# The GRU one step behind the LSTM, its candidate behind the next step's gates I and G, and propagation behind reset's and update's input products

### What is the reference?

```python
# LSTM step
a = xw_t + prev_h @ Wh
i, f, o = sigmoid(a[:, :H]), sigmoid(a[:, H:2*H]), sigmoid(a[:, 2*H:3*H]); g = tanh(a[:, 3*H:])
next_c = f * prev_c + i * g
next_h = o * tanh(next_c)
...
# GRU step on x_t = x + LSTM output
z = sigmoid([x_t, h] @ Wz + bz);  r = sigmoid([x_t, h] @ Wr + br)
h_cand = tanh([x_t, r * h] @ Wh + bh)
h_new = (1 - z) * h + z * h_cand
h_next = tanh(h_new @ Wp + bp) if prop else h_new      # prop: every 4th step
```

### What was edited?

GRU_LATE moves from GRU_FIRST + 2 to GRU_FIRST + 1, so reset and update of GRU step g are made in the loop turn before the one they had, and its candidate and new state in the turn behind that, after the LSTM's gates I and G. Propagation follows reset's and update's input products of the next GRU step. VectorE, ScalarE and GpSimd are ordered to match, and each late wide group stands one turn earlier up to the skipped turns 20, 24 and 28.

```diff
-LATE_STEPS = (17, 18, 19, 20, 22, 23, 24, 26, 27, 28, 30, 31)
+LATE_STEPS = (17, 18, 19, 21, 22, 23, 25, 26, 27, 29, 30, 31)
...
-    GRU_LATE = GRU_FIRST + 2
+    GRU_LATE = GRU_FIRST + 1
...
+        def candidate_at(i):
+
+            return gru_at(i - 1)
+
         def propagated_at(i):
 
-            return [g for g in gru_at(i - 1) if gru_prop(g)]
+            return [g for g in candidate_at(i) if gru_prop(g)]
...
# TensorE
-            pe.wait_ge(wg_low, GRU_PIECES)
-            pe.wait_ge(gru_bias, 1)
-            gru_x_products(0, (R_, Z_))
             for i in range(GRU_LATE, STEPS + 1):
                 for _ in lstm_at(i):
                     lstm_h_products(i, (0, 1))
+                for g in candidate_at(i):
+                    gru_c(g)
+                for _ in lstm_at(i):
+                    lstm_h_products(i, (2, 3))
+                if i == GRU_LATE:
+                    pe.wait_ge(wg_low, GRU_PIECES)
+                    pe.wait_ge(gru_bias, 1)
+                for g in gru_at(i):
+                    gru_x_products(g, (R_, Z_))
+                for g in propagated_at(i):
+                    gru_p(g)
                 for g in gru_at(i):
                     gru_x_products(g, (C_,))
-                for g in propagated_at(i):
-                    gru_p(g)
-                for _ in lstm_at(i):
-                    lstm_h_products(i, (2, 3))
-                for g in gru_at(i):
                     gru_rz(g)
-                for g in gru_at(i + 1):
-                    gru_x_products(g, (R_, Z_))
-                for g in gru_at(i):
-                    gru_c(g)
                 lstm_late(i)
...
# ScalarE
-                for g in propagated_at(i):
-                    gru_p(g)
+                for g in candidate_at(i):
+                    gru_gate(C_, g, c_sum, cand_tanh, g + 1, back[:, 4:5])
                 for _ in lstm_at(i):
                     lstm_gate(i, 2)
                     lstm_gate(i, 3)
                     lstm_cell(i)
+                for g in propagated_at(i):
+                    gru_p(g)
+                if LSTM_ROUGH <= i + 1 < LSTM_STEPS:
+                    put_back(i + 1)
                 for g in gru_at(i):
                     gru_gate(R_, g, r_sum, r_tanh, g + 1, back_half[:, 4:5])
                     gru_gate(Z_, g, z_sum, z_tanh, g + 1, back_half[:, 4:5])
                     gru_za(g)
-                if LSTM_ROUGH <= i + 1 < LSTM_STEPS:
-                    put_back(i + 1)
-                for g in gru_at(i):
-                    gru_gate(C_, g, c_sum, cand_tanh, g + 1, back[:, 4:5])
...
# VectorE
                 for _ in lstm_at(i):
                     lstm_sum(i, 0)
                     lstm_sum(i, 1)
-                for g in propagated_at(i):
-                    gru_p_sum(g)
+                for g in candidate_at(i):
+                    gru_sum(C_, c_mm, c_sum, g + 1, gru_rough(g))
                 for _ in lstm_at(i):
                     lstm_u(i)
                     lstm_sum(i, 2)
-                for g in propagated_at(i):
-                    gru_propagate(g)
...
+                for g in candidate_at(i):
+                    gru_zc(g)
+                    gru_state(g)
                 for _ in lstm_at(i):
                     lstm_sum(i, 3)
                     lstm_v(i)
                     lstm_cell(i)
+                for g in propagated_at(i):
+                    gru_p_sum(g)
+                for _ in lstm_at(i):
+                    lstm_o(i)
+                for g in propagated_at(i):
+                    gru_propagate(g)
+                for _ in lstm_at(i):
+                    lstm_state(i)
...
                 for g in gru_at(i):
                     gru_sum(R_, r_mm, r_sum, g + 1, gru_rough(g))
-                for _ in lstm_at(i):
-                    lstm_o(i)
-                for g in gru_at(i):
+                    gru_rh(g)
                     gru_sum(Z_, z_mm, z_sum, g + 1, gru_rough(g))
-                    gru_rh(g)
-                for _ in lstm_at(i):
-                    lstm_state(i)
-                for g in gru_at(i):
-                    gru_zc(g)
-                    gru_sum(C_, c_mm, c_sum, g + 1, gru_rough(g))
-                    gru_state(g)
```

More of the change, by code:

```diff
@@ L991, in _ @@
             pool.wait_ge(x_scaled, X_CHUNKS + 1)
[L992 to L995, removed]
+            for i in range(GRU_FIRST, STEPS + 1):
+                for n in candidate_at(i):
                     make_keep(n)
+                    if n >= GRU_WARM:
+                        make_out(n)
                 if i < LSTM_STEPS:
@@ L999, in _ @@
                     split_x1(i - GRU_FIRST)
-                for n in gru_at(i):
-                    if n >= GRU_WARM:
-                        make_out(n)
+                if i in LATE_SPLITS:
+                    split_wide(LATE_SPLITS[i])
             def general_split(i, warm):
@@ L1424, in _ @@
                 weights_at(i)
[L1425 to L1428, removed]
             for i in range(GRU_LATE, STEPS + 1):
-                if i == LSTM_STEPS:
-                    lstm_gaps(h_lstm[:, (LSTM_STEPS - 1) % 2])
                 for _ in lstm_at(i):
@@ L1439, in _ @@
                     lstm_sum(i, 2)
-                for g in propagated_at(i):
-                    gru_propagate(g)
+                if i == GRU_LATE:
+                    gru_biases()
+                if i == GRU_LATE + 1:
+                    for n in H_STAGES:
+                        dve.wait_ge(stored[n], 16 * stage_total(n))
+                for g in candidate_at(i):
+                    gru_zc(g)
+                    gru_state(g)
                 for _ in lstm_at(i):
@@ L1445, in _ @@
                     lstm_cell(i)
+                for g in propagated_at(i):
[6 more added lines that the diff above has]
+                    lstm_state(i)
+                if i == LSTM_STEPS:
+                    lstm_gaps(h_lstm[:, (LSTM_STEPS - 1) % 2])
                 for g in gru_at(i):
                     gru_sum(R_, r_mm, r_sum, g + 1, gru_rough(g))
-                for _ in lstm_at(i):
-                    lstm_o(i)
-                for g in gru_at(i):
+                    gru_rh(g)
                     gru_sum(Z_, z_mm, z_sum, g + 1, gru_rough(g))
-                    gru_rh(g)
-                for _ in lstm_at(i):
-                    lstm_state(i)
-                for g in gru_at(i):
-                    gru_zc(g)
-                    gru_sum(C_, c_mm, c_sum, g + 1, gru_rough(g))
-                    gru_state(g)
                     if gru_prop(g) and p_biased(g) == g // CHUNK + 1:
```

### What did one profiled run look like?

One profiled execution on the slowest core, in us unless ns is written; L12 is line 12 of the kernel. 1 busy time (PEld: TensorE's weight loads), 2 busy tenths in 40 slices (PEclk: granted clock), 3 DMA queues, 4 the chain that ended last, 5 costly groups with the idle time before them and its releaser, 6 DMA issues.

```text
span 1140.5 us, 71105 instructions; the slowest of 8 cores (1129.7 to 1140.5 us)
## 1 busy us (share of the span) xinstructions
PE 1074.3 (94%) x32476; PEld 1063.2 (93%) x32476; DVE 822.7 (72%) x2299; ACT 557.2 (49%) x1507; POOL 241.6 (21%) x507
## 2 busy tenths in 40 slices
PE   2999999999999999999999999999999999999994
PEld 2999999999889999999999999999999999999994
DVE  6867435435666687887777777788877788877884
ACT  2575467544555444444444444444444444444441
POOL 1101011020111111122222222222222222222221
PEclk9999999999999999999999999999999999999997
DMA  8885333322112011101111111111111111111100
GB/s 273 272 259 160 95 90 90 94 78 58 32 49 68 22 51 33 31 24 41 32 42 41 32 41 32 42 32 41 42 32 41 32 41 33 41 41 32 32 14 14
DMA packets 54405, 72.82 MB, mean 64 GB/s; under 512 B 3536, under 2 KB 36304, under 8 KB 51664
## 3 DMA queue, kind: packets, MB, share of 16 engines
q1 hardware_dynamic: 54096, 68.19, 20.4%
HBM read 47.20 MB, written 20.97 MB: 60 GB/s over the span
## 4 chain that ended last, share of the span: by engine, by line
PE 89%; DVE 7%; issue 2%; ACT 1%; DMA 1%; SPq 0%; DVEq 0%
PE ps L551 70%; PE ps L573 19%; DVE pre L1241 1%; DVE piece_max L1098 1%; DVE g_both L1241 1%; DMA xs<-in_x 1%; DVE prop_parts L1383 1%; DVE prop_parts L1376 0%; DVE cell L1279 0%; DVE v_ L1274 0%; ACT g_both L786 0%; DVE largest L1164 0%; DVE arena L1142 0%; ACT gates L786 0%; DVE pow L1091 0%
## 5 line engine op out<-in xcount | busy, mean ns | idle before, releaser
L551 PE MATMUL ps<-h_parts,arena 128*128 128x64 f16 (+1 forms) x11968 | 380.1, 191 | 7.9 <-issue 5.9
L551 PEld LDWEIGHTS ps<-h_parts,arena 128*128 128x128 f16 x11968 | 360.8, 98 | 10.8 <-issue 9.2
L551 PE MATMUL ps<-x_parts,arena 128*128 128x64 f16 (+1 forms) x7872 | 258.1, 192 | 11.5 <-DVE g_both L1241 11.4
L551 PEld LDWEIGHTS ps<-x_parts,arena 128*128 128x128 f16 x7872 | 240.9, 98 | 13.8 <-issue 11.7
L786 ACT ACTIVATE gates<-pre,back_half 128x128 f32<-128x128 f32 x252 | 101.3, 402 | 251.0 <-DVE pre L1241 250.8
L1241 DVE TENSOR_REDUCE pre<-ps 128x128 f32<-128x384 f32 x336 | 179.7, 553 | 51.5 <-PE ps L551 50.7
L573 PE MATMUL ps<-g_both,arena 128*128 128x128 f16 x3328 | 192.2, 220 | 4.4 <-DVE arena L1142 2.1
L573 PEld LDWEIGHTS ps<-g_both,arena 128*128 128x128 f16 x3328 | 188.8, 99 | 5.1 <-issue 5.1
L1241 DVE TENSOR_REDUCE g_both<-ps 128x128 f32<-128x384 f32 (+1 forms) x286 | 153.6, 537 | 47.2 <-PE ps L551 41.2
L551 PE MATMUL ps<-g_parts,arena 128*128 128x64 f16 (+1 forms) x4592 | 149.1, 192 | 3.9 <-DVE g_parts L1358 3.6
L775 ACT ACTIVATE shared<-ps,bias_raw,x_sum_back 128x128 f32<-128x128 f32 x256 | 96.0, 460 | 106.6 <-PE ps L573 94.8
(11 more groups left out here) (124 smaller groups left out, 1013.6 us busy)
## 6 DMA issues: line engine op xcount, KB each, us to landing
shared<-kept_store SPq DMA_DIRECT2D x104, 256.0 KB, 2.8
kept_store<-shared SPq DMA_DIRECT2D x64, 256.0 KB, 2.8
arena<-in_weights SPq DMA_DIRECT2D x15, 1024.0 KB, 16.3
xs<-in_x SPq DMA_DIRECT2D x4, 1024.0 KB, 21.5
out<-shared SPq DMA_DIRECT2D x16, 256.0 KB, 2.1
h_raw<-in_h SPq DMA_DIRECT2D x1, 2.0 KB, 1.6
bias_raw<-in_biases SPq DMA_DIRECT2D x1, 16.0 KB, 2.7
```

Source lines behind the costliest of these rows:

```text
L551: ins = mm(slots(b)[:, 1:1 + parts, m, :], part(piece, w)[:, n * D + m * P:n * D + (m + 1) * P], state[:, n, 0:parts, :], start=first and ...
```

### How fast was the old version?

| | before |
|---|---|
| median of 3 runs | 1134.24 us (1133.52 to 1135.27) |
| profiled execution | 1142.24 us, span of its slowest core 1140.5 us |
| PE (TensorE matmul) busy | 1074.3 us, 94% |
| DVE (VectorE) busy | 822.7 us, 72% |
| ACT (ScalarE) busy | 557.2 us, 49% |
| POOL (GpSimd) busy | 241.6 us, 21% |
| chain that ended last | PE 89%, DVE 7%, issue 2% |
| mean granted TensorE clock, all cores | 0.989 to 0.994 |

### What happened to the run time?

About level: a run takes 0.23% less time than it did.

The new order took 1130.93 us (median of 20 runs, 1129.09 to 1135.6), the old one 1134.26 us (20 runs, 1129.52 to 1138.46). The medians lie 3.3 us apart. The ratio is 0.9977, 95% interval 0.9966 to 0.9988: faster by 0.23%.

What follows compares the result with a forecast made beforehand. The prediction took TensorE to bound the long stretch where LSTM and GRU run together, so only its waits count. Its terms, +11 +1 -4 -2 -2 = +4 us, gave 1138 us, range 1131 to 1143.

Steps and rivals of the forecast that it cites:

- The step that failed: Where LSTM and GRU run together: TensorE bounds the kernel with its work unchanged, so only its waits can move the end.
- The wait for the propagated state: Steady steps: with less work covering propagation's chain, TensorE waits about 0.9 us, 0.6 more, 18 times: +11 us.
- the step after the warm-up: The step after the warm-up, whose chain is longer, adds about 1 us.
- The first GRU steps: Early GRU: 11.4 us of gate-sum waits mostly go; three less-covered propagation steps and three without wide group cost 1.2 each: net -4.
- The tail: End of kernel: one lone GRU step fewer removes two of three GRU-state waits; the last, 2.4 us, stays: -2 us.
- Lost clock: Shorter early waits may also save a little lost clock: -2 us.
- the terms on waits: TensorE's waits: steady steps +11, step after the warm-up +1, first GRU steps -4, tail -2 us.

### Why was the prediction wrong?

The forecast was 1138 us, slower by 4; the kernel takes 1130.93, faster by 3.3 (ratio 0.9977, 0.9966 to 0.9988).

**The main cause.** The kernel is faster because TensorE stops less often inside its products for want of instructions: 5.5 and 4.8 us of such gaps in two traces of the new order, 17.5 and 12.1 us in two of the old one. That outweighs 3.4 us of added waits. (The traced runs of the old order took longer than most; in the timed runs the gaps are an estimated 4.3 us fewer, as worked out below.) It was shown by lowering the gaps in another manner. With the step-by-step loads of the LSTM's input sums cut from 256 to 64 KB, the waits stayed and the gaps fell to 6.3 us in the old order and 4.2 in the new one; the old order then ran at 0.9951 and the new one at 0.9949 of the kernel before. In the mean span of the eight cores, which varies less from run to run, the new order leads by 1.5 us with full loads and trails by 0.9 (standard error 0.5) with small ones. So once the gaps are nearly equal, nothing is left of its lead.

**The step that failed** was the first: TensorE's work is unchanged, "so only its waits can move the end". The products were unchanged, but their issue was not. Matmuls that should start 29 ns apart had holes in them, most at the border of two 16 KB instruction packets, and the page counts the short ones as busy and the longer ones as idle by "issue". The profile of the kernel before had two hints that I passed by. Of TensorE's idle time 7.5 us was put down to issue (TensorE's waits: us in total, times, longest us):

```profile
PE ps L551 <- issue: 7.5, 13, 1.6
```

And its busy 1074.3 us were over what the matmuls need at their own pace, about 1048 us. Not all of that is gaps, since the page also adds the drawn length behind every run of matmuls: after the change, with the same 32,476 matmuls, it is still 1063.4.

**The wait for the propagated state**, forecast to grow from 0.3 to 0.9 us in 18 steps (+11), did so: 5.4 us became 15.2 (+9.8), and the step after the warm-up 0.8 became 1.4 (forecast +1). Counted by the starts of the matmuls, the steady part as a whole gained 8.3 us of waits. With that wait taken away in the new kernel (reset and update read the unpropagated state) it took 1116.1 us against 1135.6 of the kernel before on that chip, so the wait does lie on the path. It was forecast at its full price, and that was nearly right: without it the gaps grew only from about 5 to 9 us, a fifth of the 19.8 us of waits taken away.

**The first GRU steps** were to lose 4 us of waits and lost 4.4. The 11.4 us of waits for gate sums went; three waits for the LSTM's state of up to 1.2 us and two for propagation of 1.2 each came, where three were forecast.

**The tail**, with one GRU step fewer that runs alone, was to lose 2 us and lost 2.2.

**Missed**: up to the start of the first GRU step the waits grew by 1.8 us. Its input products stand one turn earlier than they did, and TensorE now stops before them for 1.6 to 1.8 us.

**Lost clock**: 2 us less were forecast, and nothing was gained. In the first traces the granted clock falls to the lower level (1.2 GHz) for 3.4 us one to four times per core before the tail in the old order and two or three times in the new one. The time lost to it in those stretches was 3.0 and 3.5 us in the old traces and 3.8 and 3.3 in the new ones.

So the waits came to +3.4 us (51.6 against 48.2, means of two traces each) where the terms on waits made +6: their mechanisms held, with the start of the GRU missed, and the kernel still went the other way.

**From the traces to the measured time.** Both traced old executions were slower than most (1142.24 and 1136.12 us against medians of 1133.4 to 1135.6), and so had more gaps than is usual. In timed runs on one chip the mean span of the cores was 1126.8 us (old, 17 runs) and 1125.3 (new, 10 runs), and the slowest core's 1131.7 and 1128.9. Over the 16 cores of the two old traces span and gaps go together (correlation 0.96), on a line of 1116.5 us plus 1.08 per us of gaps. By it 1126.8 stands for 9.5 us of gaps, an estimate; the new order's 5.2 is 4.3 less, and with 3.4 us more of waits and 0.3 us less of matmuls this makes -1.2 against a measured -1.5. That is about half of the 2.8 us between the slowest cores. The other half comes from how they differ: the gaps differ from core to core, and the slowest stood 4.9 us over the mean in the old order and 3.6 in the new one. The metric is the slowest core.

**What stays open** is how much of the fewer gaps each cause has. A longer wait does lower them: with propagation between F's and O's products the old order waited 21.3 us in the steady part and had 4.1 us of gaps there, instead of 13.1 and 7.2. But the new order has 1.0 to 1.6 at 18 us of waits. The traces show that it also meets the data transfers a little less often, and that this is not enough. Take the borders of the steady part, eight cores, after which 80 or more data packets are in flight within 1 us: 169 and 160 in the two old traces, 173 with the longer wait, 129 and 121 in the new order. Of them 34 and 30% had a gap at the border behind them in the old order, 15% with the longer wait, 3% in the new order. So fewer meetings are a small part, the longer wait is a larger one, and what else makes the new order's packets arrive in time stays open; no run moved the loads without changing their size or the waits.

### What carries over to other kernels?

When one engine runs nearly without pause in a long unrolled program, count its waits and also the holes inside its unbroken runs: busy time minus count times pace, and idle time put down to issue. A reorder that keeps the work and adds a wait can lower those holes, and transfers that have nothing to do with the engine's data can raise them. Price a new wait at nearly its full length all the same: here only a fifth of a removed wait came back as such holes, and 13.9 us of added waits cost about 12.

### What did the hardware show that was not expected?

- TensorE at 29.2 ns for each matmul uses a 16 KB packet of instructions in 3.7 us. In the old kernel's steady part a packet that came too late had started its transfer on average 1.4 us (first trace) and 1.5 us (second) after TensorE passed the border before, the others 0.9 and 0.8 us; on cores 0, 3 and 5 of the first trace the resumed matmul came 2.2 to 3.2 us after that start. In the 1 us before such a late start 35 and 47 data packets were in flight, before the others 18 and 19. The transfer itself took 1.16 and 1.12 us against 1.08 and 1.06. So most of the delay lies before the packet's transfer begins. Data packets are not needed for it: of the borders with fewer than 10 of them in flight in the next 1 us, 22 and 10% still had a gap at the border behind them in the old kernel, 2% in the new one.
- After the 0.9 us wait in the new kernel the packet that begins at the next border starts 0.47 us after it, and the start drifts back to 0.8 to 0.9 us over the next seven or eight packets; in the old kernel, with a wait of 0.3 us, it is 0.9 to 1.1 us throughout (0.8 to 1.0 in the second trace). A pause is felt in the packets of the following 30 us. The wait is not all: in the old order with a wait of 1.0 us the start is 0.66 us and drifts to 0.9 to 1.0.
- Cores that run the same program differ in span mostly by their gaps: 13.1 to 21.2 us of gaps with spans of 1129.7 to 1140.5 us in the first trace of the old kernel.
